# Four-layer network, attention layer: turned head groups go to the value bank one group later, and the second scores use other banks

## The edit

The turn of a group moves from the last unit of the group to unit 1 of the following group, and writes the value bank A2 instead of A1 or B7; VectorE's division moves to unit 3 of the following group. The next group's first value product now waits for the division (`o_norm`) instead of the copy (`o_sb`); the wait for the division ahead of a group's first second score goes. All loops get four more units, in which the last group is turned. The first l0 uses three banks for the second scores (A1, B6, B7; before A1, B6). The l0 beside moe uses two (A1, B7; before A1), and its first scores, which alternated between A0 and B7 throughout, do so only up to unit 25 and use A0 after that.

```diff
+TURN_AT, NORM_AT, TURNS = 1, 3, 4
+L0_UNITS = LEAD + GROUPS * SLOTS + TURNS
...
-    l0_odd=[1.04] * LEAD + [0.99] * (GROUPS * SLOTS) + [1.01] * (2 + LN_UNITS),
+    l0_odd=[1.04] * LEAD + [0.99] * (GROUPS * SLOTS + TURNS) + [1.01] * (2 + LN_UNITS),
...
-    ("l0_odd", "ffn"): (0.8721, [(27, 0.980), (38, 1.067), (38, 1.000), (7, 0.997)],
+    ("l0_odd", "ffn"): (0.8721, [(27, 0.980), (38, 1.067), (42, 1.000), (7, 0.997)],
...
-    ("l0", "moe"): (1.0019, [(12, 1.018), (4, 1.303), (27, 1.116), (38, 0.985), (38, 1.088), (7, 0.717)],
+    ("l0", "moe"): (1.0019, [(12, 1.018), (4, 1.303), (27, 1.116), (38, 0.985), (42, 1.088), (7, 0.717)],
...
             if batch[1] == 2:
-                return (A0, B7)[n % 2], n - 1
+                return ((A0, B7)[n % 2], n - 1) if u < LEAD - 1 else (A0, n)
...
-        def st_bank(first, j):
-            return ((A1, B6)[j % 2], j - 1) if first else (A1, j)
-        def turn_bank(first):
-            return B7 if first else A1
+        def st_bank(batch, first, j):
+            if batch[1] == 2:
+                return (A1, B7)[j % 2], j - 1
+            return ((A1, B6, B7)[j % 3], j - 2) if first else (A1, j)
...
-                        if i == 0:
+                        if i == 0 and g < GROUPS:
                             pe.wait_ge(m_in[g], at(f"m_in{g}", 16))
-                            if g and not first:
-                                pe.wait_ge(s["o_norm"], at("o_norm", g))
...
                             if kt == 0 and g:
-                                pe.wait_ge(s["o_sb"], at("o_sb", g))
+                                pe.wait_ge(s["o_norm"], at("o_norm", g))
...
-                        if i == SLOTS - 1:
-                            pe.wait_ge(s["o_sb"], at("o_sb", g + 1))
-                            if g and first:
-                                pe.wait_ge(s["o_norm"], at("o_norm", g))
-                            turn_tiles(bank[turn_bank(first)], lambda t: tiles_a[:, 4 + g % 2, t * P:(t + 1) * P]).then_inc(s["o_t"], 1)
+                        if i == TURN_AT and g:
+                            pe.wait_ge(s["o_sb"], at("o_sb", g))
+                            turn_tiles(bank[A2], lambda t: tiles_a[:, 4 + (g - 1) % 2, t * P:(t + 1) * P]).then_inc(s["o_t"], 1)
...
-                        if i == SLOTS - 1:
+                        if i == NORM_AT and g:
+                            g -= 1
                             dve.wait_ge(s["o_t"], at("o_t", g + 1))
-                            v = bank[turn_bank(first)][:].rearrange("p (t h c) -> p t h c", t=T, c=VROW)
+                            v = bank[A2][:].rearrange("p (t h c) -> p t h c", t=T, c=VROW)
```

More of the change, by code:

```diff
@@ L103 @@
 UNIT_TIMES = dict(
-    l0=[0.3] * (2 * PRELUDE) + [5.0] * 4 + [1.04] * LEAD + [0.99] * (GROUPS * SLOTS) + [1.01] * (2 + LN_UNITS),
-    l0_odd=[1.04] * LEAD + [0.99] * (GROUPS * SLOTS) + [1.01] * (2 + LN_UNITS),
+    l0=[0.3] * (2 * PRELUDE) + [5.0] * 4 + [1.04] * LEAD + [0.99] * (GROUPS * SLOTS + TURNS) + [1.01] * (2 + LN_UNITS),
+    l0_odd=[1.04] * LEAD + [0.99] * (GROUPS * SLOTS + TURNS) + [1.01] * (2 + LN_UNITS),
     ffn=[1] + [1.09] * (len(PROJ) + 1) + [0.86] * (T * EF) + [0.5] * 2 + [t for u in range(STEPS) for t in step_times(u)]
@@ L384, in l0 @@
                     load_tokens(at, par, b)
-                for u in range(GROUPS * SLOTS + LEAD):
+                for u in range(L0_UNITS):
                     g, i = divmod(u, SLOTS)
@@ L630, in l0 @@
                     pe.wait_ge(s["stack_a"], at("stack_a", 16 * 3))
-                for u in range(LEAD + GROUPS * SLOTS):
+                for u in range(L0_UNITS):
                     g, i = divmod(u, SLOTS)
@@ L654, in l0 @@
                         j = g * GROUP * T + min(i, GROUP * T)
-                        if i == 0:
+                        if i == 0 and g < GROUPS:
                             pe.wait_ge(m_in[g], at(f"m_in{g}", 16))
-                            if g and not first:
-                                pe.wait_ge(s["o_norm"], at("o_norm", g))
-                        if i < GROUP * T:
+                        if i < GROUP * T and g < GROUPS:
                             h, kt = GROUP * g + i % GROUP, i // GROUP
-                            to, gone = st_bank(first, j)
+                            to, gone = st_bank(batch, first, j)
                             if gone > 0:
@@ L667, in l0 @@
                                stack[0:STACK_ROWS, 0, h, :]).then_inc(s["st_out"], 1)
-                        if i > GROUP and i % GROUP == 1:
+                        if i > GROUP and i % GROUP == 1 and g < GROUPS:
                             kt, done = i // GROUP - 1, GROUP * T * g + i - 1
@@ L992, in l0 @@
                                 act.wait_ge(s["pv"], at("pv", j - RING_A + 1))
-                            act.activation(probs_a[:, j % RING_A, :], bank[st_bank(first, j)[0]][:], ACT.Exp).then_inc(s["st_exp"], 1)
-                        if i == GROUP * T + 1:
+                            act.activation(probs_a[:, j % RING_A, :], bank[st_bank(batch, first, j)[0]][:], ACT.Exp).then_inc(s["st_exp"], 1)
+                        if i == GROUP * T + 1 and g < GROUPS:
                             act.wait_ge(s["pv"], at("pv", GROUP * T * (g + 1)))
```

## What the kernel has to compute

```python
q = rmsnorm(x @ Wq.T + bq, norm_q_w)      # 16 heads of 8
k = rmsnorm(x @ Wk.T + bk, norm_k_w)
v = x @ Wv.T + bv
attn = softmax(einsum('bqhd,bkhd->bhqk', q, k) * scale)
out = einsum('bhqk,bkhd->bqhd', attn, v)
x = layernorm(x + out @ Wo.T + bo)
# then: attention with expert values (causal), gated linear attention, top-2 mixture of experts
```

## The kernel as it stood

| | before |
|---|---|
| median of 3 runs | 1257.35 us (1256.41 to 1259.36) |
| the profiled execution | 1254.14 us, span 1252.4 us |
| PE busy | 1103.7 us (88%) |
| DVE busy | 744.2 us (59%) |
| ACT busy | 517.5 us (41%) |
| mean granted clock of TensorE | 0.952 |
| reduction of a first score (L1305, DVE) | x256, mean 684 ns |
| exponential of a second score (L993, ACT) | x256, mean 596 ns |
| TensorE's share of the chain that ended last | 75% |

### Profiler output for the unedited kernel

The page is one execution under the profiler, slowest core; times in us unless marked ns, Lnnn a source line. Parts: engine busy times, 40 slices in busy tenths (PEclk is TensorE's granted clock), DMA queues, the critical chain, the costliest instruction groups (busy, mean ns, idle before and its releaser), DMA issues.

```text
span 1252.4 us, 17158 instructions
## 1 busy us (share of the span) xinstructions
PE 1103.7 (88%) x4696; PEld 536.9 (43%) x4696; DVE 744.2 (59%) x1759; ACT 517.5 (41%) x1069; POOL 29.5 (2%) x31
## 2 busy tenths in 40 slices
PE   3886999998989989977879869999979999899797
PEld 1122434543356644643323333354433665456442
DVE  4863966535687656756754258664439866476512
ACT  3264246552324415224356531656440443242243
POOL 2000000000000000000000000000001000000000
PEclk8698999998999999997999979999999999899898
DMA  3514000000010010004200140000000100100000
GB/s 108 173 61 159 2 2 3 2 2 0 1 68 2 2 68 1 1 18 117 79 21 1 50 160 2 2 1 2 2 1 16 53 1 1 68 1 1 11 1 9
DMA packets 18818, 39.73 MB, mean 32 GB/s; under 512 B 3430, under 2 KB 15462, under 8 KB 17110
## 3 DMA queue, kind: packets, MB, share of 16 engines
q1 hardware_dynamic: 18716, 38.51, 9.8%
HBM read 30.91 MB, written 7.59 MB: 31 GB/s over the span
## 4 chain that ended last, share of the span: by engine, by line
PE 75%; DVE 10%; issue 6%; ACT 5%; DMA 3%; DVEq 0%; SPq 0%; ACTq 0%
PE bank L583 69%; DVE m_tok L1305 3%; PE bank L770 3%; PE bank L588 3%; ACT probs_a L993 2%; DMA experts<-w_in 1%; DVE vals L1385 1%; DMA k_scr<-probs_a 1%; DVE x_tok L1238 1%; DMA region<-k_scr 1%; DVE tiles_b L1431 1%; ACT tiles_a L997 0%; ACT f_q L1029 0%; DVE tiles_b L1643 0%; ACT tiles_b L1161 0%
## 5 line engine op out<-in xcount | busy, mean ns | idle before, releaser
L583 PE MATMUL bank<-region 128*128 128x128 f32 (+3 forms) x1120 | 258.6, 337 | 49.1 <-ACT probs_a L993 14.7
L1305 DVE TENSOR_REDUCE m_tok<-bank 128x1 f32<-128x512 f32 x256 | 168.9, 684 | 92.2 <-PE bank L583 91.5
L583 PEld LDWEIGHTS bank<-region 128*128 128x128 f32 (+2 forms) x1120 | 124.2, 149 | 228.8 <-DVE m_tok L1305 72.4
L993 ACT ACTIVATE probs_a<-bank 128x512 f32<-128x512 f32 x256 | 149.7, 596 | 171.4 <-PE bank L583 170.7
L1154 ACT ACTIVATE probs_b<-bank,b1c 128x512 f32<-128x512 f32 x128 | 88.0, 688 | 144.6 <-PE bank L583 144.6
L1431 DVE TENSOR_TENSOR tiles_b<-bank,tiles_b 128x512 f32<-128x512 f32 x128 | 88.3, 690 | 94.1 <-PE bank L583 93.5
L583 PE MATMUL bank<-probs_b,experts 128*128 128x512 f32 x256 | 133.7, 604 | 8.8 <-DMA region<-k_scr 6.7
L583 PE MATMUL bank<-tiles_b,experts 128*128 128x512 f32 x256 | 136.4, 614 | 0.1
L583 PE MATMUL bank<-x_chan,experts 128*128 128x512 f32 x256 | 136.1, 615 | 0.0
L583 PE MATMUL bank<-experts,x_chan 128*128 128x512 f32 x256 | 123.0, 604 | 2.0 <-DVE vals L1385 1.5
L1064 ACT ACTIVATE p_ring<-p_ring,f_negmax 128x128 f32<-128x128 f32 (+3 forms) x128 | 71.5, 559 | 81.8 <-DVE f_negmax L1404 80.9
(11 more groups left out here) (214 smaller groups left out, 1131.2 us busy)
## 6 DMA issues: line engine op xcount, KB each, us to landing
experts<-w_in SPq DMA_DIRECT2D x4, 2048.0 KB, 8.0
experts<-ve_in SPq DMA_DIRECT2D x2, 2048.0 KB, 7.7
experts<-oe_in SPq DMA_DIRECT2D x2, 2048.0 KB, 12.4
region<-q_scr SPq DMA_DIRECT2D x4, 864.0 KB
region<-k_scr SPq DMA_DIRECT2D x4, 864.0 KB
k_scr<-probs_a SPq DMA_DIRECT2D x6, 384.0 KB, 4.2
k_scr<-p_ring SPq DMA_DIRECT2D x6, 384.0 KB, 12.6
region<-q_scr SPq DMA_DIRECT2D x4, 288.0 KB
```

The lines of the kernel that those rows point to most:

```text
L583: return pe.matmul(o, lhsT=l, rhs=r, start=start, stop=stop, skip_group_check=True)
L993: act.activation(probs_a[:, j % RING_A, :], bank[st_bank(first, j)[0]][:], ACT.Exp).then_inc(s["st_exp"], 1)
L1305: dve.tensor_reduce(m_tok[:, n:n + 1], bank[s_bank(batch, first, u, n)[0]][:], AX.X, ALU.max).then_inc(s["s_max"], 1)
```

## On the chip

New time over old: 1.0173, so slower.

With the change the kernel takes 1279.09 us (median of 4 runs, 1274.93 to 1282.44) against 1256.88 us before (4 runs again); the ratio is 1.0173 with a 95% interval of 1.0145 to 1.0202. It is 22 us slower.

A forecast was written before the change was run, and what follows sets the result against it. TensorE was taken to bound the kernel, though not equally everywhere. Gains of 2 (copy), 2 (exponentials), 3 (beside the last layer) and 0.5 us (odd stages) sum to 7.5 us, giving 1250 us, range 1242 to 1259.

The forecast's parts named there:

- Beside the second layer there is little to give.: Two odd-batch stages beside the second layer: TensorE works 153.82 of 160 us, so little to give; gain 0.5 us.
- The four nearly empty units shift the interleaving by an amount with either sign, counted as zero.: Static interleaving of the stages: four nearly empty units shift it by an amount of either sign, counted as zero.
- The three moved waits bring 7.5 us.: Copy waits 2 us, first-stage exponentials 2, second scores beside last layer 3, plus odd stages 0.5: sum 7.5 us.
- Beside the last layer the wait mostly changes its name.: Beside the last layer: first-score reductions replace most exponential waits (10.2 us attacked); only the last group gains; 3 us.
- The strongest way to the other side: first scores on one bank, 8 us beside the last layer.: Beside the last layer: bunched first scores wait for the previous maximum, adding 8 us, 1261 us; slower by over 0.2%: 0.17.

## Review

### Why the prediction was wrong

The forecast was 1250 us, from 1257, and 1279 was measured: the wrong direction. The main cause is the order of the units. TensorE, VectorE and ScalarE each follow a fixed order, in which the units of the attention stage alternate with those of the layer beside it, and the order is computed from unit times; a unit is a small step of a stage, such as one score. Four more units, added so that the last group can be turned later, lengthen the attention stage's list and so put nearly every unit of it one to three partner units earlier. With the four units alone, doing nothing, the kernel took 1280.8 us against 1257.5; with the whole change but every unit in its old place it took 1250.1. Of the difference between the traces before and after the change, 16.6 of 23.8 us lie in the two stages beside the second layer.

A part of the loss comes with a lower granted clock of TensorE. The four runs of the change had a mean clock of 0.932 to 0.940, and of 19 runs of the kernel before all but one had 0.941 to 0.952. Single runs of like clock are 13 us apart: 1282.4 against 1269.2 us at 0.933, and 1274.9 at 0.940 against 1261.5 at 0.941. That agrees with the idle time of TensorE, 12.7 us more in the trace. Whether the lower clock of the other runs follows from the new order or was drawn by chance is not shown. The gain with every unit in its old place stands at like clock too: 1250.3 to 1252.2 us in four runs at 0.944 against one of 1259.1 us of the kernel before.

Point by point:

- *Beside the second layer there is little to give.* True for gains, and misread for losses. TensorE was busy for 183 of 194 us there before, but that is a property of the old order, not of the stage. After the change its idle time in the two stages rose from 22.8 to 36.2 us.
- *The four nearly empty units shift the interleaving by an amount with either sign, counted as zero.* This is the step that failed. It is no noise around zero: moving the units of the kernel before earlier, with no other edit, cost 13.0 us, and moving them later cost 11.8 us. Both directions lose, so the old order stood at or near a best place for this pair of stages; that its unit times had been fitted is inferred from this. The term was worth 23.3 us in the kernel before and 29.0 us with the rest of the change in place. Not every slip is dear: the late units alone cost at most 1.4 us a stage.
- *The three moved waits bring 7.5 us.* The sum came out: with the old order kept, the change gained 7.4 us (ratio 0.9941, 0.9912 to 0.9970). Its terms are not confirmed, so a part of the hit may be luck. By the length of the stages in one trace each, they were 3.9 us in the first attention stage (forecast 4), 2.1 beside the second layer (0.5) and 5.4 beside the last layer (3), but that trace is of a run 6.8 us faster than its kernel's median, and the changed kernel's first stage took 113.7, 118.9 and 119.6 us in three traces of the same instructions. The waits for the copy halved about as forecast (2.5 to 1.1 us in the first stage, 1.7 to 0.8 beside the last layer), but TensorE's waits as a whole fell by less: in the list of the first stage, up to the addition at its end, from 10.6 to 9.1 us, where the division is a new wait of 1.1 us that the sum left out. Beside the last layer those for exponentials, maxima and the copy fell from 15.2 to 13.4 us.
- *Beside the last layer the wait mostly changes its name.* It did: with every unit in its old place, 10.7 us of waits for exponentials over that whole stage were replaced by waits for the maxima, which rose from 2.2 to 12.0 us.
- *The strongest way to the other side: first scores on one bank, 8 us beside the last layer.* The direction was named, the place was not. That stage grew by 2.3 us only. It grew by 2.6 us with the four units alone, without the banks, and shrank by 5.4 with the banks in the old order: what it lost it lost by the order, too.

Over the first stage beside the second layer, waits for the maxima of the first scores went from 2.4 us (7 times) to 5.6 (12 times), that for the copied gates (gmT) from 0.3 to 1.3, and that for VectorE's product (L1431, after the change L1428) from 0.9 to 2.7. The last one shows how a slip turns into idle time. These are TensorE and VectorE around it, before the change (start, duration, instruction; in brackets the idle time before it and what ended it; some rows left out):

```profile
280.24 1.16 PE L583 MATMUL bank<-wo,tiles_a 128*128 128x128 f32 x8 [0.25 <-ACT tiles_a L1002]
281.33 1.09 PE L583 MATMUL bank<-probs_b,vals 128*64 128x128 f32 x16
281.53 0.69 DVE L1340 TENSOR_TENSOR x_tok<-bank,x_tok 128x512 f32<-128x512 f32 x1 [0.56 <-PE bank L583]
282.35 1.13 PE L583 MATMUL bank<-tiles_b,experts 128*128 128x512 f32 x2
282.91 0.79 PE L583 MATMUL bank<-gmT,pick_wide 128*128 128x512 f32 x1
283.84 0.69 DVE L1431 TENSOR_TENSOR tiles_b<-bank,tiles_b 128x512 f32<-128x512 f32 x1 [0.18 <-PE bank L583]
284.59 0.66 PE L588 MATMUL bank<-ident,gm_tok 128*128 128x128 f32 x4 [0.88 <-DVE tiles_b L1431]
```

and after it:

```profile
290.32 1.05 PE L583 MATMUL bank<-wo,tiles_a 128*128 128x128 f32 x8
291.13 0.48 PE L583 MATMUL bank<-gmT,pick_wide 128*128 128x512 f32 x1
291.51 0.69 DVE L1337 TENSOR_TENSOR x_tok<-bank,x_tok 128x512 f32<-128x512 f32 x1 [1.94 <-PE bank L583]
292.23 0.87 DVE L1223 BATCH_NORM_STATS2 ln_st_a<-x_tok 128x6 f32<-128x128 f32 x4
293.25 0.38 DVE L1227 BATCH_NORM_AGGREGATE ln_mv_a<-ln_st_a 128x2 f32<-128x6 f32 x4
293.55 0.69 DVE L1428 TENSOR_TENSOR tiles_b<-bank,tiles_b 128x512 f32<-128x512 f32 x1
294.30 1.01 PE L588 MATMUL bank<-ident,gm_tok 128*128 128x128 f32 x4 [2.69 <-DVE tiles_b L1428]
```

In both, VectorE has the attention layer's addition, the two steps of its normalisation and then the product that TensorE's transposes wait for, and each takes as long as before. What differs is TensorE's side. Before, three groups of other products came behind the attention layer's last ones (wo), the last of them ended at 283.70 us, and TensorE waited 0.88 us. After the change only one product of 0.48 us is left there, as the others are issued ahead of wo; it ended at 291.61 us, and TensorE waited 2.69 us. Most of the loss comes from earlier units, though. With units 0 to 70 put back in their old places and those from 71 on left displaced, the change took 1257.8 us instead of 1279.1. In the kernel before, moving only units out of 13 to 36 by one cost 1.0 us in these two stages, moving units 13 to 90 by one to three cost 12.6. By elimination, then, most of the loss sits in about units 37 to 70, beside the start of the second layer's attention steps; no run moved these alone.

The Trainium skill, page "Perfetto Trace Analysis", section "Optimization Strategy", says that where the most-contended engine changes over time, interleaving such stretches may improve performance. This kernel's trace agrees in part: TensorE is busy for 94% of these stages (183.0 of 194.2 us), against 78% where the attention runs alone (39.16 of 50 us), and a displacement of one to three units costs about 12 us.

What stays open: the remaining 7.7 us between the change with its first 71 units beside the second layer restored and the change wholly in the old order. In the traces, which are 16.0 us apart, 5.8 us lie in the stage beside the last layer, which kept the new order (170.7 against 164.9), and 5.9 in the first stage, whose instructions are the same and whose clock was 0.78 against 0.84. No run changed the order beside the last layer alone.

### What to carry to other kernels

In a kernel whose engines follow an order computed from a table of times, every added unit, empty or not, is a change to the whole order: recompute where each unit lands, and price that before pricing the waits the edit removes. When an edit needs more units, give them no weight in the table, or rescale the rest so that the old places hold; here no weight turned a loss of 22 us into a gain of 7. A stage in which the busiest engine is at 94% has little to gain, and, as here, can have a lot to lose. Compare single runs only at like granted clock.

### What the runs showed of the hardware

The first stage runs on its own, and its instructions stood in one and the same order in the kernel before and in the one that had only units 13 to 36 of a later stage moved. In the profiled executions it took 117.6 us at a mean granted clock of 0.86 and 125.3 us at 0.75. With four empty units added it took 125.1 us at 0.75, and its trace shows where: TensorE's clock is at full, 2.4 GHz, from 60 to 95 us and at half, 1.2 GHz, from 100 to 130 us (columns: stretch, length, busy, clock, DMA share, GB/s):

```profile
90.00:95.00 5.00, 3.25 (x23) 1.00 0.85 291
95.00:100.00 5.00, 4.35 (x17) 0.67 1.01 433
100.00:105.00 5.00, 4.74 (x18) 0.50 0.28 118
```

In the kernel before, the same work at 95 to 105 us ran at full clock:

```profile
90.00:95.00 5.00, 3.25 (x24) 1.00 0.94 338
95.00:100.00 5.00, 3.56 (x16) 1.00 1.03 439
100.00:105.00 5.00, 4.21 (x23) 1.00 0.15 62
```

It had the same busy time of 3.25 us in the 5 us ahead of it, so TensorE's busy time there does not tell the two apart. The Trainium skill, page "TensorE: Matmul & The Clock Gate", section "What's actually happening", says that the count of slow products at the start varies from run to run of one kernel. These traces show the like of it in the middle of a kernel: one and the same stage at 0.86 and at 0.75.

Over whole executions the time goes with the clock. The kernel before took 1269.2 us in the run with a mean clock of 0.933 and 1254.6 to 1255.7 in five runs with 0.950. Differences of 7 us between two single executions are therefore no evidence here; the times compared above are medians of 4 to 19 runs, and where the clocks of two stages differ, their lengths alone do not show what an edit did.
